# Cross attention on eight cores: pairwise chunk maxima, low parts on another engine, and a new order around the turn

### What is the reference?

```python
Q = (hidden_states @ Wq.T + bq).reshape(B, L, NH, HD)
K = (vision_features @ Wk.T + bk).reshape(B, Vn, NH, HD)
Vv = (vision_features @ Wv.T + bv).reshape(B, Vn, NH, HD)
scores = jnp.einsum('blhd,bvhd->bhlv', Q, K) / np.sqrt(HD)
scores = jnp.where(mask, scores, -jnp.inf)
attn = jax.nn.softmax(scores, axis=-1)
ctx = jnp.einsum('bhlv,bvhd->blhd', attn, Vv).reshape(B, L, H)
x = hidden_states + ctx @ Wo.T + bo
# then a layer norm of x, scaled by ln_g and shifted by ln_b
```

### Which lines change?

The maximum of a step is taken as five element-wise maxima of neighbouring pairs of chunks into one buffer (`best`) and one join, in place of a strided reduction for each round and two joins. The low parts of the items after the first go from GpSimd to VectorE, between its other work. Value tiles are laid out by halves, so a value bank is evicted in one copy. The turn stands behind three of the 24 value steps, the spread behind eight (each step is three products). In the last steps one round of scores goes inside the values, and the order of ScalarE, TensorE and GpSimd in the tail is changed.

```diff
-        v_sb = sb("v_sb", [P, NCH, NPAIR, VW])
+        v_sb = sb("v_sb", [P, 2, NCH, NPAIR // 2, VW])
         k_sb = sb("k_sb", [P, S])
 
         q_sb = sb("q_sb", [P, NG, B, 2, L])
-        first_top = sb("first_top", [P, NJ, PW])
-        part_top = sb("part_top", [P, 2, NJ, PW])
+        best = sb("best", [P, NJ, 2, PW])
...
-            return c_lo_ready, 2 + (b - 1) * NP + i + 1
+            return c_lo_ready_v, len(LO_V) + (b - 1) * NP + i + 1
...
                     times_v(t - 1)
-                turn_top(t)
                 if t == LAST - 1:
                     score(LAST, 0)
-                project_v(t + 1, 0, 6)
+                project_v(t + 1, 0, 3)
+                turn_top(t)
+                project_v(t + 1, 3, 8)
                 spread_top(t)
-                project_v(t + 1, 6, 24)
-
-            score(LAST, 1)
+                project_v(t + 1, 8, 19)
+                if t == LAST - 1:
+                    score(LAST, 1)
+                project_v(t + 1, 19, 24)
+
             out_product(0, 0)
             out_product(0, 1)
             score(LAST, 2)
             times_v(LAST - 1)
             out_product(0, 2)
+            turn_top(LAST)
             out_product(0, 3)
             out_product(1, 0)
+            spread_top(LAST)
             out_product(1, 1)
-            turn_top(LAST)
-            spread_top(LAST)
             add_residual()
...
-                pairs = slice((g // 2) * NPAIR // 2, (g // 2 + 1) * NPAIR // 2)
-                for c in range(2):
-                    copied = nc.scalar.copy(
-                        v_sb[0:SC, first + c, pairs, :].rearrange("p a (h d) -> p a h d", d=HD)[:, :, 0:3:2],
-                        part_bank(t, "v", n)[0:SC, c * DH:(c + 1) * DH].rearrange("p (a h d) -> p a h d", h=2, d=HD))
-                copied.then_inc(v_ready, 1)
+                nc.scalar.copy(
+                    v_sb[0:SC, g // 2, first:first + 2].rearrange("p c a (h d) -> p (c a) h d", d=HD)[:, :, 0:3:2],
+                    part_bank(t, "v", n)[0:SC, :].rearrange("p (a h d) -> p a h d", h=2, d=HD)).then_inc(v_ready, 1)
...
                 evict_scores(t, 0)
+                if g == 0 and b:
+                    split_hi(b, 5)
                 if t:
                     exps(t - 1, 2)
                 evict_k(t + 1, 0)
+                evict_scores(t, 1)
                 if ahead:
                     split_hi(b + 1, 0)
-                elif g == 0 and b:
-                    split_hi(b, 5)
-                evict_scores(t, 1)
+                evict_k(t + 1, 1)
                 if ahead:
                     split_hi(b + 1, 1)
-                evict_k(t + 1, 1)
                 evict_scores(t, 2)
+                evict_k(t + 1, 2)
                 if ahead:
                     split_hi(b + 1, 2)
-                evict_k(t + 1, 2)
                 if t == LAST - 1:
                     evict_scores(LAST, 0)
                     split_wo_hi(0)
                     split_att_hi(slice(0, NG), slice(0, TR), 2 * NG)
-                    split_wo_hi(1)
                 evict_v(t + 1, 0)
                 if ahead:
                     split_hi(b + 1, 3)
                 exps(t, 0)
                 if t == LAST - 1:
-                    split_wo_hi(2)
+                    split_wo_hi(1)
                 evict_v(t + 1, 1)
-                exps(t, 1)
+                if t < LAST - 1:
+                    exps(t, 1)
+                else:
+                    evict_scores(LAST, 1)
+                evict_v(t + 1, 2)
                 if ahead:
                     split_hi(b + 1, 4)
-                if t == LAST - 1:
-                    split_wo_hi(3)
-                evict_v(t + 1, 2)
-
-            evict_scores(LAST, 1)
+
+            exps(LAST - 1, 1)
             exps(LAST - 1, 2)
             evict_scores(LAST, 2)
+            split_wo_hi(2)
+            split_wo_hi(3)
...
-            def split_lo(i):
-                dve.wait_ge(c_hi_ready, i + 1)
+            def split_lo(b, i):
+                dve.wait_ge(c_hi_ready, b * NP + i + 1)
                 keys = slice(i * SP_, (i + 1) * SP_)
-                nc.vector.tensor_tensor(c_lo[:, :, keys], piece(0, i), c_hi[:, :, keys].bitcast(F32),
+                nc.vector.tensor_tensor(c_lo[:, :, keys], piece(b, i), c_hi[:, :, keys].bitcast(F32),
                                         ALU.subtract).then_inc(c_lo_ready_v, 1)
 
+            def pair_top(t, i, first):
+
+                made = (t * NQ + i) * 2 - 1 - t + first // 2
+                dve.wait_ge(scores_ready, (t * NQ + i) * SH + first + 2)
+                if t or i:
+                    dve.wait_ge(pair_top_ready, made)
+                c = i * SH + first
+                nc.vector.tensor_tensor(best[0:SC], scores(t, slice(c, c + 2)),
+                                        scores(t, slice(0, 2)) if c == 2 else best[0:SC],
+                                        ALU.max).then_inc(pair_top_ready, 1)
+
             def round_top(t, i):
-
-
-                best = first_top[0:SC] if t == LAST else ps_m[0:SC, 0:NJ * PW].rearrange("p (j n) -> p j n", j=NJ)
-                some = scores(t, slice(i * SH, (i + 1) * SH)).rearrange("p j c n -> p j n c")
-                if i == 0 and 0 < t < LAST:
-                    dve.wait_ge(shifted, t * NQ)
-                dve.wait_ge(scores_ready, (t * NQ + i + 1) * SH)
-                nc.vector.tensor_reduce(part_top[0:SC, i - 1] if i else best, some, AX.X, ALU.max).then_inc(part_top_ready, 1)
                 if i:
-                    dve.wait_ge(part_top_ready, t * NQ + i + 1)
-                    if i == 2:
-                        dve.wait_ge(two_top_ready, t + 1)
+                    pair_top(t, i, 0)
+                pair_top(t, i, 2)
+                if i == NQ - 1:
+                    dve.wait_ge(pair_top_ready, (t + 1) * 5)
                     nc.vector.scalar_tensor_tensor(
-                        out=top[0:SC] if i == 2 else best, in0=best, scalar=FLOOR, in1=part_top[0:SC, i - 1],
-                        op0=ALU.max, op1=ALU.max).then_inc(top_ready if i == 2 else two_top_ready, 1)
+                        out=top[0:SC], in0=best[0:SC, :, 0], scalar=FLOOR, in1=best[0:SC, :, 1],
+                        op0=ALU.max, op1=ALU.max).then_inc(top_ready, 1)
...
             for t in range(T):
-                for i in range(1 if t == LAST else 0, NQ):
-                    round_top(t, i)
+                b, g = divmod(t + 1, NG)
+                ahead = g == NG - 1 and b < B - 1
+                behind = g == 0 and 0 < b < B
+                round_top(t, 0)
+                if behind:
+                    split_lo(b, 4)
+                    split_lo(b, 5)
+                round_top(t, 1)
+                if ahead:
+                    split_lo(b + 1, 0)
+                    split_lo(b + 1, 1)
+                round_top(t, 2)
                 if t == LAST:
                     normalise(t - 1)
+                if ahead:
+                    split_lo(b + 1, 2)
                 row_top(t)
-                if t == LAST - 1:
-                    round_top(LAST, 0)
-                for i in range(NQ):
-                    shift(t, i)
+                shift(t, 0)
+                shift(t, 1)
+                if ahead:
+                    split_lo(b + 1, 3)
+                shift(t, 2)
...
-            for b in range(1, B):
-                for i in range(NP):
-                    split_lo(b, i)
...
+            pool.wait_ge(wo_loaded, 32)
+            pool.wait_ge(x_in, 16)
+            nc.gpsimd.tensor_tensor(y[0:TR], y[0:TR], bo_out[0:TR, :].unsqueeze(1).to_broadcast([TR, NT, D]),
+                                    ALU.add).then_inc(xb_ready, 1)
             split_wo_lo(0)
```

More of the change, by code:

```diff
@@ L37 @@
 VW = 3 * HD
+STAGE = (NCH + 4) * NPAIR // 2 * VW
 EPS = 1e-5
@@ L114, in build_program @@
         wv_raw = stage[:, at:at + KT * D].rearrange("p (h k n) -> p h k n", h=2, k=KT)
-        v_flat = v_sb[:, :, :, :].rearrange("p c a n -> p (c a n)")
-        c_stage = v_flat[:, 8 * NPAIR * VW:8 * NPAIR * VW + NR * KT * SP_].rearrange(
+        v_flat = v_sb[:, :, :, :, :].rearrange("p h c a n -> p (h c a n)")
+        c_stage = v_flat[:, STAGE:STAGE + NR * KT * SP_].rearrange(
             "p (r k n) -> p r k n", r=NR, k=KT)
@@ L165, in build_program @@
         scores_ready = sem("scores_ready")
-        part_top_ready = sem("part_top_ready")
-        two_top_ready = sem("two_top_ready")
+        pair_top_ready = sem("pair_top_ready")
         top_ready = sem("top_ready")
@@ L385, in times_v @@
                                 ps_o[32 * j:32 * j + 32, h * L:(h + 1) * L],
-                                v_sb[0:SC, c, g * NJ + j, HD * h:HD * h + 32],
+                                v_sb[0:SC, g // 2, c, g % 2 * NJ + j, HD * h:HD * h + 32],
                                 p_ring[0:SC, t % 2, j, c, h * L:(h + 1) * L],
@@ L698, in _ @@
             split_wk_lo(0)
-            split_lo(0)
-            split_lo(1)
-            split_lo(3)
```

(18 more changed lines are left out.)

### What did one profiled run look like?

One profiled execution on the slowest core, in us unless ns is written; L12 is line 12 of the kernel. 1 busy time (PEld: TensorE's weight loads), 2 busy tenths in 40 slices (PEclk: granted clock), 3 DMA queues, 4 the chain that ended last, 5 costly groups with the idle time before them and its releaser, 6 DMA issues.

```text
span 473.5 us, 14126 instructions; the slowest of 8 cores (466.8 to 473.5 us)
## 1 busy us (share of the span) xinstructions
PE 417.6 (88%) x6489; PEld 359.5 (76%) x6489; DVE 343.6 (73%) x317; ACT 275.3 (58%) x426; POOL 60.8 (13%) x38
## 2 busy tenths in 40 slices
PE   1899799989989898989989999969989999998852
PEld 1798687869788787869787888869788887877631
DVE  2345668787777777877877877766677777888884
ACT  3535284776838283867738382945828293847542
POOL 1410000052200000053100000131300000004302
PEclk9899899999999999999999999988999999999876
DMA  7950000022200000042300000052200000000001
GB/s 200 288 216 1 0 2 3 1 90 88 88 3 1 3 2 3 1 111 66 89 1 2 3 1 3 1 156 60 83 32 1 3 1 3 1 5 0 3 1 40
DMA packets 5724, 19.64 MB, mean 41 GB/s; under 512 B 738, under 2 KB 866, under 8 KB 5410
## 3 DMA queue, kind: packets, MB, share of 16 engines
q1 hardware_dynamic: 5666, 18.75, 13.3%
HBM read 18.28 MB, written 0.46 MB: 40 GB/s over the span
## 4 chain that ended last, share of the span: by engine, by line
PE 45%; DVE 23%; ACT 21%; issue 7%; DMA 3%; SPq 0%; ACTq 0%; DVEq 0%
DVE part_top_sb L637 16%; ACT p_ring_sb L510 11%; PE ps_v L333 5%; PE ps_v L332 5%; PE ps_v L334 5%; PE ps_keys L350 5%; ACT p_ring_sb L516 5%; PE ps_k L332 3%; PE ps_o L384 3%; PE ps_k L333 3%; PE ps_k L334 3%; PE ps_m L366 3%; ACT c_hi_sb L476 2%; PE ps_m L361 2%; DMA p_ring_sb<-wvT 2%
## 5 line engine op out<-in xcount | busy, mean ns | idle before, releaser
L637 DVE TENSOR_REDUCE part_top_sb<-p_ring_sb 125x448 f32<-125x1792 f32 x32 | 106.4, 3325 | 18.8 <-ACT p_ring_sb L510 18.8
L510 ACT ACTIVATE p_ring_sb<-ps_keys,mask_bias_sb 125x448 f32<-125x448 f32 x192 | 106.7, 650 | 17.5 <-PE ps_keys L350 17.5
L660 DVE TENSOR_TENSOR p_ring_sb<-p_ring_sb,ps_m 125x1792 f32<-125x1792 f32 x48 | 94.1, 2015 | 26.9 <-PE ps_m L366 26.9
L516 ACT ACTIVATE p_ring_sb<-p_ring_sb 125x1792 f32<-125x1792 f32 x48 | 82.2, 1712 | 16.0 <-DVE p_ring_sb L660 16.0
L497 ACT COPY v_sb_sb<-ps_v 125x256 f32<-125x256 f32 x62 | 20.2, 379 | 121.5 <-PE ps_v L334 121.4
L332 PE MATMUL ps_v<-wv_hi_sb,c_hi_sb 128*125 128x256 f32 x248 | 77.9, 314 | 0.0
L774 POOL TENSOR_TENSOR c_lo_sb<-raw_sb,c_hi_sb 128x1000 fp32r<-128x1000 f32 x19 | 41.0, 2159 | 277.0 <-ACT c_hi_sb L476 277.0
L637 DVE TENSOR_REDUCE ps_m<-p_ring_sb 125x448 f32<-125x1792 f32 x15 | 51.2, 3414 | 32.1 <-ACT p_ring_sb L510 32.1
L333 PE MATMUL ps_v<-wv_lo_sb,c_hi_sb 128*125 128x256 f32 x248 | 71.3, 288 | 0.0
L334 PE MATMUL ps_v<-wv_hi_sb,c_lo_sb 128*125 128x256 f32 x248 | 71.1, 287 | 0.0
L350 PEld LDWEIGHTS ps_keys<-q_sb_sb,k_sb_sb 32*125 32x125 f32 x1536 | 47.2, 186 | 18.2 <-issue 16.0
(11 more groups left out here) (105 smaller groups left out, 578.9 us busy)
## 6 DMA issues: line engine op xcount, KB each, us to landing
raw_sb<-ctxT SPq DMA_DIRECT2D x21, 500.0 KB, 4.0
v_sb_sb<-ctxT SPq DMA_DIRECT2D x3, 500.0 KB, 10.3
p_ring_sb<-wvT SPq DMA_DIRECT2D x2, 512.0 KB, 12.5
p_ring_sb<-wqT SPq DMA_DIRECT2D x1, 1024.0 KB, 13.9
wo_out_sb<-woT SPq DMA_DIRECT2D x1, 1024.0 KB, 4.8
p_ring_sb<-wkT SPq DMA_DIRECT2D x1, 768.0 KB, 15.6
p_ring_sb<-xT SPq DMA_DIRECT2D x1, 448.0 KB, 12.1
y_sb<-x_rows SPq DMA_DIRECT2D x1, 448.0 KB, 7.5
```

The costliest lines, as they stand in the source:

```text
L510: nc.scalar.activation(scores(t, i * SH + c), ps_keys[0:SC, :, c * PW:(c + 1) * PW], ACT.Identity, bias=mask_bias[0:SC, at:at + 1]).then_i ...
L516: nc.scalar.activation(some, some, ACT.Exp).then_inc(exp_done, 1)
L637: nc.vector.tensor_reduce(part_top[0:SC, i - 1] if i else best, some, AX.X, ALU.max).then_inc(part_top_ready, 1)
L660: nc.vector.tensor_tensor(some, some, ps_m[0:SC, 0:NJ * PW].rearrange("p (j n) -> p j n", j=NJ).unsqueeze(2).to_broadcast([SC, NJ, SH, PW] ...
```

### How fast was the old version?

| | before |
|---|---|
| time, median of 3 runs | 476.93 us (475.94 to 477.64) |
| the profiled execution: time, span of its slowest core | 475.41 us, 473.5 us |
| TensorE busy, of the span | 417.6 us (88%) |
| VectorE busy | 343.6 us (73%) |
| ScalarE busy | 275.3 us (58%) |
| GpSimd busy | 60.8 us (13%) |
| chain that ended last, by engine | PE 45%; DVE 23%; ACT 21% |
| its largest line | DVE part_top_sb L637 16% |
| granted TensorE clock, slowest core | 0.968 |

### What happened to the run time?

The kernel now needs 3.6% less time.

The changed kernel takes 458.91 us (median of 4 runs, 458.67 to 460.15), against 476.44 us for the kernel before in the same comparison: a ratio of 0.9635, 95% interval 0.9607 to 0.9662. It is 17.5 us faster. The profiled run took 458.9 us; the span of its slowest core is 457.1 us.

The account below looks back on a forecast made before the run. TensorE was taken to set the pace through the fifteen steps, held up most at the turn of the maxima. Sum: 476.9 - 14 (steady wait) - 4.5 (tail) = 458.4 us, range 452 to 465.

Parts of the forecast that it names:

- The wait at the turn goes: At the turn of the maxima in the steps, nearly all of TensorE's steady 15.8 us wait should go: -14 us.
- Both together are more than the mean wait: At the turn: maximum ready some 2.3 us earlier plus nine value products ahead exceed the wait of about 1.3 us a step.
- The low parts as a load that VectorE can bear, GpSimd being no limit: Moving 18 low parts adds 22 us to VectorE, which stays below TensorE as maxima fall from some 10.6 to 5.3 us a step.
- The tail: After the steps: turn put 5 us earlier, about 3 from the order and 2.3 from the shorter maximum; -4.5 us after possible loss.
- as the forecast feared in passing: In the tail, some gain may be lost where weights' high parts wait behind the last eviction on ScalarE.
- The way to the other side: Low parts before the maxima, behind ScalarE's high parts, lengthen the turn's wait by 22 us: about 480 us; slower 0.03.
- The estimate of 1.05 us for a pair maximum: On VectorE, each maximum of contiguous pairs was put at half the width of a 2.02 us subtraction, about 1.05 us.

### Why was the prediction right in its sum, and not in its terms?

The forecast was 458.4 us, the measured time 458.91 us. The main cause of the gain is the shorter maximum. In the kernel before, TensorE waited 15.8 us in 12 steps for the maximum that it turns; with contiguous pair maxima of 1.09 us in place of strided reductions of 3.33 us, put into that kernel alone, the time fell to 463.95 us (ratio 0.9733, 0.9692 to 0.9773), 12.7 of the 17.5 us. Put back alone into the changed kernel, the reductions cost 0.024 of the time and brought 10.2 us of waiting back. Of the rest, 4.0 us come from the low parts on VectorE: with them back on GpSimd the changed kernel took 462.77 us. The later turn and the order of the tail, each put back alone, have no effect that could be measured. The single value copy was not tried alone; together with those two it has none either (ratio 0.9733 with the pair maxima alone, 0.9720 with the three added).

That the sum came out so close is partly luck. It held about 3 us for the order of the tail, which brought nothing, and 14 us for the steps, which brought 12.8 us; it held no gain for the low parts on VectorE, which brought 4.0 us.

Point by point:

- **The wait at the turn goes: right.** It fell from 15.8 to 0.3 us. The steps shrank by 11.7 us, or 12.8 us when the 1.14 us of scores that moved into them are set off; 14 us were forecast. TensorE's idle time in the steps fell from 26.9 to 13.9 us, and its busy time hardly changed, so the gain there is in waits and hardly in the clock. About 2.5 us of the wait came back elsewhere. TensorE's waits that the profile puts down to "issue", nothing it shows, rose from some 8 to some 10.5 us a core (sum of its rows, median of 8 cores), which is as much; that one paid for the other was not shown.
- **"Both together are more than the mean wait": true, but one was enough.** The forecast added nine value products ahead of the turn to the shorter maximum. With the turn back at its old place the kernel took no longer (ratio 0.9602), and TensorE waited there 1.3 us. With the old reductions, the later turn was worth 14.9 us of the steps. The two are substitutes, and the forecast's sum held since it counted the wait once.
- **The low parts as a load that VectorE can bear, GpSimd being no limit: the step that failed.** The forecast weighed the move only by VectorE's load and gave it no gain. For the kernel before that was right: its reductions took 3.40 us beside GpSimd's work and 3.30 us otherwise (medians). It did not hold for a kernel with pair maxima. Two of them took 2.29 us alone and 5.80 us beside two low parts on GpSimd, when these were put back there, and the two steps that prepare the second and the third item took 27.64 and 27.04 us in place of 24.37 and 24.36 us (median of the cores, from one spread to the next). TensorE waited 1.9 us at the turn in each of the two. The rest goes with its clock: over all steps its idle time grew by 3.0 us and its busy time, for the same instructions, by 3.3 us, at a granted clock of 0.987 in place of 0.996. The step that prepares the fourth shows no such loss (28.86 and 29.74 us); TensorE has a wait for "issue" of some 3 us in it in either kernel, and so the maximum has that time. The move cost VectorE 22 us and gained 4.0 us of time, because it took GpSimd away from beside the maxima. The Trainium skill says why, in "SBUF — State Buffer", section "Who interferes with whom": a VectorE instruction with two SBUF inputs contends with a GpSimd instruction that reads SBUF, and the one that started first blocks the other, while a reduction does not contend on this chip. The traces agree: 5.80 us against 2.29 us for the pair maxima, 3.42 us against a median of 3.34 us for a reduction beside a low part.
- **The tail: the size nearly right, the reason wrong.** 4.5 us were forecast, about 3 from the new order. The tail shrank from 38.01 to 33.13 us, of which 1.14 us is the score that moved out of it: 3.7 us. With the old order in the changed kernel it is 33.14 us without that score, so the order gave nothing and the shorter maximum all; put alone into the kernel before, the pair maxima took the tail from 38.01 to 33.44 us. TensorE's granted clock in the tail rose too, from 0.744 to 0.822, but among the changed kernel's cores a tail at 0.73 to 0.75 is about 1 us longer than one at 0.87 (33.5 and 33.9 us against 32.6 us), so this is the smaller part. The forecast counted one shorter reduction; there are two on the way. In the kernel before, the last step's first reduction (3.48 us) stood in front of the shifts of the step before; as a pair maximum, in the same place, it took 1.23 us. Whatever the new order gains may be eaten as the forecast feared in passing, though no run shows it without this loss: TensorE waited 2.46 us for low parts of weights whose high parts now stand behind the last eviction, and the join of the maximum took 1.57 us beside GpSimd's work on them, in place of 0.73 us.

  The reduction in front of the shifts, in the kernel before, and the pair maximum in its place in the changed kernel with the old order of the tail:

```profile
427.90 3.48 DVE L637 TENSOR_REDUCE first_top_sb<-p_ring_sb 125x448 f32<-125x1792 f32 x1 [2.00 <-ACT p_ring_sb L510]
```

```profile
411.00 1.23 DVE L633 TENSOR_TENSOR best_sb<-p_ring_sb 125x896 f32<-125x896 f32 x1
```

- **The way to the other side** was low parts in front of the maxima that lengthen the wait at the turn. Something like it exists: with low parts on VectorE, the old reductions and the old place of the turn, the wait grew to 23.8 us and the kernel was slower than before (ratio 1.0146). What kept it away here is the room that the short maxima leave: in the changed kernel VectorE waited 3.35 us a step for the turn to end (50.3 us in 15 steps), about 0.6 us of it the turn's own products.
- **The estimate of 1.05 us for a pair maximum**, half of a subtraction, was close: 1.09 us. The Trainium skill has (N+151)/0.96 ns for an addition of two float32 tensors in "VectorE: DVE Perf Modes", section "The TRN2 errata — SBUF-src ops pay a fixed extra latency per instruction"; an estimate by it for 896 elements is 1.09 us, and the trace agrees with 1.09 us.

### What carries over to other kernels?

When a wait is to be shortened, look for the one term that is longer than the wait, and do not add up a second cure: a shorter producer and a later consumer replace each other. Before an operation changes its kind, ask what runs beside it on the other engine: an operation with two SBUF inputs on VectorE can be slowed by GpSimd where the reduction it replaces was not, and moving the neighbour's work onto VectorE can then be cheaper although VectorE does more. A wait of TensorE can cost more than its length when its granted clock falls around it, so compare its busy time for the same instructions too. A total that comes out right says little about its terms: undo each part.

### What did the runs show of the hardware?

- A pair maximum (two SBUF inputs, 896 elements) beside GpSimd's subtractions took up to 3092 ns against a median of 1093 ns. The profile books the extra time as busy time of the maximum, so it shows in a group's mean and maximum and not as idle time.
- A subtraction of 1792 elements with one input in SBUF and one in PSUM, beside the same work of GpSimd, took 2.01 us, as it did alone.
- In the kernel before, TensorE waited 3.3 us for the maximum in the first step, and its granted clock from 48 to 60 us was 0.86 on all eight cores. In the changed kernel that wait was 0.3 us, and the clock from 46 to 60 us was 1.00 on all of them.
- A reduction over four elements that lie 448 bytes apart took 3.33 us for 1792 elements, 1.86 ns each; a pair maximum took 1.09 us for 896 results, 1.22 ns each, though it reads two operands.
